# A bound of three on the gathers in flight, in the edge stage of a graph attention and expert kernel

**Profiler page.** The page is one execution under the profiler, slowest core; times in us unless marked ns, Lnnn a source line. Parts: engine busy times, 40 slices in busy tenths (PEclk is TensorE's granted clock), DMA queues, the critical chain, the costliest instruction groups (busy, mean ns, idle before and its releaser), DMA issues. The chain is left out here.

```text
span 2076.6 us, 35280 instructions
## 1 busy us (share of the span) xinstructions
PE 1770.8 (85%) x9138; PEld 1522.2 (73%) x9139; DVE 1060.3 (51%) x3018; ACT 1078.4 (52%) x3260; POOL 1143.0 (55%) x1164
## 2 busy tenths in 40 slices
PE   8999867878887887888788788878768999999997
PEld 6888766766675676766677676766647989899886
DVE  6323145666666666666566666656676422112111
ACT  2222446676667667657666766766666422222221
POOL 4100277777777777777777777777615542222222
PEclk9999857887889888888888878978977999999999
DMA  7453344444444444444444444443429988777773
GB/s 252 180 192 149 137 111 110 111 113 111 109 112 112 109 110 113 111 110 112 111 110 112 113 109 109 112 112 107 114 87 327 301 255 243 247 245 244 252 213 91
DMA packets 121158, 315.51 MB, mean 152 GB/s; under 512 B 27048, under 2 KB 71336, under 8 KB 106181
## 3 DMA queue, kind: packets, MB, share of 16 engines
q0 software_dynamic: 60192, 149.24, 27.9%
q1 hardware_dynamic: 60836, 164.88, 23.0%
HBM read 257.36 MB, written 57.71 MB: 152 GB/s over the span
## 5 line engine op out<-in xcount | busy, mean ns | idle before, releaser
L798 POOL DMA_INDIRECT gath<-feats,idxT x996 | 951.9, 956 | 488.9 <-issue 294.8
L1154 PE MATMUL psP<-gath,hot 128*128 128x260 f32 x1992 | 583.6, 445 | 3.0 <-DVE gath L905 2.0
L1154 PEld LDWEIGHTS psP<-gath,hot 128*128 128x128 f32 x1992 | 418.4, 221 | 70.2 <-DVE gath L905 3.8
L1035 ACT ACTIVATE hot<-cst,ndlT 128x128 f32<-128x128 f32 x996 | 316.1, 391 | 4.7 <-PEq L325 4.7
L1138 PEld LDWEIGHTS psE<-er,hotT 128*128 128x128 f32 x1992 | 296.6, 227 | 27.6 <-issue 25.7
L1138 PE MATMUL psE<-er,hotT 128*128 x1992 | 294.8, 297 | 14.9 <-DVE er_e L829 14.8
L1045 ACT COPY hotT<-psOT 128x512 f32<-128x512 f32 x249 | 143.4, 576 | 288.2 <-PE psOT L1113 288.2
L914 DVE TENSOR_TENSOR acc<-acc,psP 128x260 f32 x498 | 210.9, 423 | 159.6 <-PE psP L1154 63.1
L1680 ACT ACTIVATE acc<-psH,w1buf 128x256 f32<-128x256 f32 (+1 forms) x344 | 122.5, 423 | 326.4 <-PE psH L1571 317.0
L1496 POOL DMA_INDIRECT out<-acc,node x66 | 102.9, 1558 | 326.3 <-DVE acc L1904 168.9
L1063 ACT ACTIVATE gath<-gath 128x64 f32<-128x64 f32 x1040 | 260.9, 337 | 0.1
(11 more groups left out here) (232 smaller groups left out, 1190.9 us busy)
## 6 DMA issues: line engine op xcount, KB each, us to landing
w1buf<-in_experts SPq DMA_DIRECT2D x43, 1030.0 KB, 8.4
w2buf<-in_experts SPq DMA_DIRECT2D x43, 1024.0 KB, 5.4
feats<-frow SPq DMA_DIRECT2D x29, 1040.0 KB, 3.9
gath<-feats,idxT POOLq DMA_INDIRECT x996
meta<-in_edges SPq DMA_DIRECT2D x464, 12.0 KB
acc<-slots_x SPq DMA_DIRECT2D x23, 258.0 KB, 7.2
gath<-in_b SPq DMA_DIRECT2D x43, 128.0 KB, 6.6
acc<-slots_x SPq DMA_DIRECT2D x20, 129.0 KB, 6.3
```

The costliest lines, as they stand in the source:

```text
L798: pool.indirect_dma_start(gath[:, r, u], None, feats, bass.IndirectOffsetOnAxis(ap=idxT[:, r, u:u + 1], axis=0)).then_inc(gath_in[r], 16)
L1035: ins = act.activation(hot[:, r, u], iota, ACT.Square, bias=ndlT[:, r, u:u + 1])
L1154: ins = pe.matmul(psP[:, bank(g, b, r), 0:FW], hot[:, r, u], gath[:, r, u], start=u % BLK == 0, stop=u % BLK == BLK - 1)
```

**Timings so far.**

| what | value |
|---|---|
| kernel, median of 3 (lowest to highest) | 2078.88 us (2078.22 to 2080.12) |
| the profiled execution, its time | 2078.42 us |
| the profiled execution, its span | 2076.6 us |
| PE busy over the span | 1770.8 us (85%) |
| GpSimd busy over the span | 1143.0 us (55%) |
| GpSimd busy in the stretch 750 to 1000 us | 189.43 us of 250 (199 instructions) |
| PE, VectorE, ScalarE busy in the same stretch | 203.09, 161.08, 163.59 us |
| granted TensorE clock in the same stretch | 0.83 of full speed |
| DMA share in the same stretch | 0.42 of 16 engines, 111 GB/s |
| first and last gather start | 243.7 us and 1497.9 us |

**Reference program.**

```python
feat_all = jnp.einsum('ni,rhid->rnhd', inputs, conv_weights)
feat_src_e = feat_all[edge_type, edge_src]
feat_dst_e = feat_all[edge_type, edge_dst]
el = jnp.sum(feat_src_e * attn_l[edge_type], axis=-1)
er = jnp.sum(feat_dst_e * attn_r[edge_type], axis=-1)
e = jax.nn.leaky_relu(el + er, negative_slope=LEAKY_SLOPE)
m = jax.ops.segment_max(e, edge_dst, num_segments=N_NODES)
ex = jnp.exp(e - m[edge_dst])
denom = jax.ops.segment_sum(ex, edge_dst, num_segments=N_NODES)
alpha = ex / denom[edge_dst]
h = jax.ops.segment_sum(alpha[..., None] * feat_src_e, edge_dst, num_segments=N_NODES)
```

**Patch.** Each buffer gets four semaphores in place of one; unit `u` of a group counts on semaphore `u % 4`. Within a group, unit `u` from the fourth on is issued only after unit `u - 3` has landed. That wait is an instruction of its own, followed by an increment of the semaphore `carrier`, as the existing waits ahead of every four gathers are. The two consumers that waited on one semaphore now wait on four.

```diff
+        FLYING = 3
+        TURNS = 4
...
-        gath_in = [sem(f"gath_in{r}") for r in range(GBUFS)]
+        gath_in = [[sem(f"gath_in{r}_{q}") for q in range(TURNS)] for r in range(GBUFS)]
...
             if isinstance(g, int):
-                return 16 * BLK * sum(SIZES[r:g + 1:GBUFS])
-            return 16 * BLK * GB * (n + 1) - (16 * BLK * SHORT if r == 0 else 0)
+                return 16 * sum(SIZES[r:g + 1:GBUFS]) * BLK // TURNS
+            return 16 * GB * BLK // TURNS * (n + 1) - (16 * SHORT * BLK // TURNS if r == 0 else 0)
+
+        def landed_before(g, r, n):
+
+            if isinstance(g, int):
+                return 16 * sum(SIZES[r:g:GBUFS]) * BLK // TURNS
+            return 16 * GB * BLK // TURNS * n - (16 * SHORT * BLK // TURNS if r == 0 else 0)
...
-                sp.wait_ge(gath_in[LAST % GBUFS], landed(LAST, LAST % GBUFS, 0))
+                for q in range(TURNS):
+                    sp.wait_ge(gath_in[LAST % GBUFS][q], landed(LAST, LAST % GBUFS, 0))
...
                         for u in range(j * QUAD, (j + 1) * QUAD):
+                            if u >= FLYING:
+
+                                wait_apart(pool, gath_in[r][(u - FLYING) % TURNS], landed_before(g, r, n) + 16 * ((u - FLYING) // TURNS + 1), carrier)
                             pool.indirect_dma_start(gath[:, r, u], None, feats,
-                                                    bass.IndirectOffsetOnAxis(ap=idxT[:, r, u:u + 1], axis=0)).then_inc(gath_in[r], 16)
+                                                    bass.IndirectOffsetOnAxis(ap=idxT[:, r, u:u + 1], axis=0)).then_inc(
+                                                        gath_in[r][u % TURNS], 16)
...
-                    dve.wait_ge(gath_in[r], landed(g, r, n))
+                    for q in range(TURNS):
+                        dve.wait_ge(gath_in[r][q], landed(g, r, n))
```

**Forecast.** The prediction took GpSimd's gathers to bound the edge stage; hidden instructions and VectorE's waits added nothing, and late landings added 13 us, about a third of 42 us, to 2079 us, giving 2092 us, range 2076 to 2130.

**After the run.** The kernel now needs 1.8% more time.

The kernel became slower: 2115.0 us (median of 8, 2112.75 to 2116.8) against 2078.67 us before (median of 8), a ratio of 1.0175 with a 95% interval of 1.0164 to 1.0186. That is 36.3 us. The profiled execution of after took 2114.75 us, and its span is 2112.9 us, also 36.3 us more than before.

What follows compares the result with a forecast made beforehand.

Steps and rivals of the forecast that it cites:

- GpSimd bounds the stage, and time lost between gathers goes to the end in full: Edge stage: 996 gathers at a pitch of 1.257 us set the time; anything added between two counts in full, 996 times.
- The added wait and increment as such are hidden: Ahead of gathers: the added instructions cost nothing, since every fourth gather already has a wait and increment at the same 0.30 us.
- VectorE's three more waits per group are off the path: VectorE in the edge stage: its three more waits per group were claimed to add no time.
- Landing plus waking is 3.61 to 3.91 us, against three pitches of 3.77 us: New wait on unit u-3: landing 2.82 to 3.12 us plus GpSimd's waking 0.79 us, just about the time available.
- Part of the gathers come up to 0.14 us late, a third of 42 us, 13 us in all: Some 900 wait-bound gathers: 42 us if all took 3.91 us, nothing at 3.61; about a third taken, 13 us.
- No gain: GpSimd before gathers: nothing it waits for is removed, its idle there being issue; faster by over 0.2% given chance 0.07.
- The other side, every wait met in time and 2079 us: Landing and waking a little shorter, waits met within the 0.30 us gap, time stays 2079 us; within 0.2% given chance 0.42.

**Why the prediction was off in size.**

The main cause of the measured outcome: GpSimd's gathers, one every 1.257 us (the pitch), set the pace of the edge stage, and the new wait, for the third gather ahead to land, leaves almost no lead: landing takes 2.79 us (median, to the semaphore's last increment) and waking 0.78 us, 3.57 us of three pitches' 3.77. So 62 of the 996 gathers are held by delays that cost nothing while GpSimd took its instructions 12 gathers ahead. Their gaps add up to 37.6 us, and the kernel lost 36.3 us (2078.67 to 2115.0 us, ratio 1.0175, interval 1.0164 to 1.0186). With the waits taken out and the four semaphores kept, the kernel took 2082.1 us beside 2081.6 us for the kernel before; with four in flight, 2083.77 us.

The prediction said 2092 us, 13 us of loss. Point by point:

- *GpSimd bounds the stage, and time lost between gathers goes to the end in full.* Right: 37.7 us more idle time of GpSimd gave 36.3 us more span.
- *The added wait and increment as such are hidden.* Right: one more increment ahead of each wait left the time at 2114.84 us, and with four in flight, where 28 of 29 waits of a full group remain, it was 2083.77 us.
- *VectorE's three more waits per group are off the path.* Right: without the waits between gathers, and with VectorE's three more waits still there, the kernel took 2082.1 us.
- *Landing plus waking is 3.61 to 3.91 us, against three pitches of 3.77 us.* Right that it is near, but placed too high: the usual case is 3.57 us, below the whole of that span, and with two in flight two gathers took 3.56 us (median). Only about one landing in twenty came too late for its wait.
- *Part of the gathers come up to 0.14 us late, a third of 42 us, 13 us in all.* This step failed: the term was 13 us and measured 37.6. It took two groups' ends for the whole spread of landings and spread a small lateness over many gathers. In fact 934 gathers were not late, and the 62 others had gaps 0.02 to 2.6 us too long. Two terms were missing. First the tail of the landings: 48 hold-ups, 17.4 us, where a landing took 3.0 to 4.5 us in place of 2.79; 30 of the 48 stood behind a read of instructions. Second a delay of about 1.6 us at every 64th gather, 14 times, 20.3 us, of which the profile before shows nothing, as its gaps are 0.30 us there too.
- *No gain.* Right; nothing that GpSimd waited for before was taken away.
- *The other side, every wait met in time and 2079 us.* This holds for 94% of the gathers, and it holds for the whole kernel with one more gather in flight.

The loss per hold-up can be counted: the delay, less what the bound leaves to spare. With three in flight 0.2 us are to spare, and a delay of 1.6 us at every 64th gather cost about 1.35 us; with four there is one pitch more to spare, and it cost about 0.1 us.

**What to carry to other kernels.**

A bound on transfers in flight costs an issuing engine its lead, and if that engine sets the pace, its price is not the mean latency against the bound but the sum of all rare delays that the lead had hidden. Measure the landing where the waiting engine sees it, at the semaphore's last increment, and add the waking. Compare the bound with the longest such sum, not with the median; here one more transfer in flight took the loss from about 36 to about 2 us, and four pitches, 5.03 us, cover nearly the longest sum seen with three in flight, 4.46 + 0.78 = 5.24 us. Gaps of constant length before a change say nothing about how large the delays behind them are.

**What the runs showed of the hardware.**

- GpSimd's sequencer ran 12 gathers, 15 us, ahead of the one in execution when no wait held it.
- A gather of 128 rows of 1040 bytes had its last packet 2.44 us and its semaphore's last increment 2.79 us after its start (medians).
- GpSimd wakes slowly: a held gather started 0.78 us after the last increment it waited for, 0.73 us after the increment behind its wait and at least 1.22 us after the last packet. In the expert stage it was 0.79 us from VectorE's end to GpSimd's start.
- From number 159 on, every 64th indirect gather started about 1.6 us later behind a passed wait than others do (2.38 in place of 0.78 us after the awaited increment), at the same numbers with two, three and four in flight and with 900 more instructions. It is unseen where the sequencer is 12 gathers ahead. Its cause is open.
- Instruction reads of 8 and 16 KB by other queues go with late landings: 30 of the 48 ordinary hold-ups stood behind one, and only 94 of the 933 gathers that were not held.
